# A four-layer graph network on one core: the third layer's scatter columns compared on VectorE instead of GpSimd

### What is the reference?

```
h = relu(layernorm(x))
x = x + L2(h, idx_i=src, idx_j=dst, f_ij=edge_attr_20, rcut_ij=edge_weight, r_ij=edge_attr_3)

# in L2
sj, vj = xs[idx_j], xv[idx_j]                       # gather, 128 + 3*128 channels
u  = r_ij / norm(r_ij);  Yv = Y1_SCALE * u
W  = (shifted_softplus(f_ij @ Wf1 + bf1) @ Wf2 + bf2) * rcut_ij[:, None]
o0a = sj * Y0
o0b = einsum('efi,ei->ef', vj, Yv) / sqrt(3)
ova = sj[:, :, None] * Yv[:, None, :]
ovb = vj * Y0
x_ij = concat(o0a*W, o0b*W, ova*W, ovb*W)           # 8*128 channels used per edge
agg = segment_sum(x_ij, idx_i, num_segments=n)      # scatter
```

### What does the change do?

GpSimd no longer compares `src_col` with the node numbers to make `EN` in the third layer; it goes on making `DT`. VectorE makes the columns: those of groups 0 and 1 ahead of the loop, those of group g + 1 in group g, behind the last product and low half of that group. The wait for the scatter that last read the buffer moves with them; the wait for the second layer's scatter goes, since VectorE has waited for that already.

```
@@ -482,14 +482,6 @@
                     if wait:
                         pool.wait_ge(sem("l2_g_ps"), g * G - G)
                     onehot_T(DT, dst_row, b, g).then_inc(sem("l2_onehots"), 1)
-                    if wait:
-                        pool.wait_ge(sem("l2_scat"), g * G - G)
-                    else:
-                        pool.wait_ge(sem("l1_scat"), T - G + b * G)
-                    for j in range(G):
-                        t = g * G + j
-                        last = pool.tensor_scalar(EN[:, b, j], node_row[:], src_col[:, t:t + 1], None, ALU.is_equal)
-                    last.then_inc(sem("l2_en"), 1)
                 for g in range(NG):
                     both_ends(g, g % 2, g >= 2)
                     if g == 1:
@@ -1489,6 +1481,16 @@
                         message(t, j % 2, not (begin and j < 2))
                         if not (begin and j == 0):
                             low(t - 1, (j - 1) % 2)
+                        if j == 3 and 0 < g < NG - 1:
+                            targets_E(g + 1, 1 - b)
+
+                def targets_E(g, b):
+
+                    if g >= 2:
+                        dve.wait_ge(sem("l2_scat"), g * G - G)
+                    onehot_E(src_col, b, g).then_inc(sem("l2_en"), 1)
+                targets_E(0, 0)
+                targets_E(1, 1)
                 group(0, 0, True, False)
                 group(0, 1, False, False)
                 for i in range(1, NG // 2 - 1):
```

### What did one profiled run look like?

How to read it: one execution, slowest core, us unless ns; L and a number is a source line. 1 busy time by engine, 2 the same in 40 slices (tenths; PEclk the granted TensorE clock), 3 DMA queues, 4 the chain that set the end, 5 groups by cost and what they waited for, 6 DMA issues and landing times.

```text
span 1034.7 us, 13635 instructions
## 1 busy us (share of the span) xinstructions
PE 926.5 (90%) x5072; PEld 718.7 (69%) x5072; DVE 665.7 (64%) x1424; ACT 448.6 (43%) x795; POOL 214.3 (21%) x157
## 2 busy tenths in 40 slices
PE   5649799899995799999999679999999999999995
PEld 3426588688884576767766538888888888888862
DVE  8674778367777688888899656544555454554434
ACT  6325432244542577676666314333333333333321
POOL 1001100234355165675555000000000000000000
PEclk9878887799998899999999989999999999999998
DMA  7003311400000233333333020000000000030000
GB/s 238 17 20 131 120 67 65 154 1 1 1 1 1 83 108 110 104 112 101 113 92 112 1 82 21 11 11 11 11 21 11 11 11 10 11 133 1 1 1 20
DMA packets 26455, 55.04 MB, mean 53 GB/s; under 512 B 4094, under 2 KB 4626, under 8 KB 25366
## 3 DMA queue, kind: packets, MB, share of 16 engines
q1 hardware_dynamic: 26390, 54.18, 16.0%
HBM read 36.85 MB, written 17.32 MB: 52 GB/s over the span
## 4 chain that ended last, share of the span: by engine, by line
PE 77%; DVE 20%; ACT 1%; issue 1%; DMA 0%; POOL 0%; DVEq 0%; SPq 0%
PE PS L752 13%; PE PS L753 13%; PE PS L1038 11%; PE PS L1054 6%; PE PS L1053 6%; PE PS L1055 6%; DVE MSG L1481 4%; PE PS L746 3%; PE PS L857 2%; PE PS L801 2%; DVE U L1473 2%; PE PS L788 1%; PE PS L1041 1%; PE PS L1040 1%; PE PS L802 1%; PE PS L803 1%
## 5 line engine op out<-in xcount | busy, mean ns | idle before, releaser
L752 PE MATMUL PS<-MSG,EN 128*128 128x512 f32 x512 | 205.0, 400 | 18.7 <-DVE MSG L1481 18.2
L753 PE MATMUL PS<-MSG,EN 128*128 128x512 f32 x512 | 200.3, 391 | 0.0
L752 PEld LDWEIGHTS PS<-MSG,EN 128*128 128x128 f32 x512 | 96.2, 188 | 54.7 <-DVE MSG L1481 33.9
L753 PEld LDWEIGHTS PS<-MSG,EN 128*128 128x128 f32 x512 | 96.4, 188 | 19.3 <-issue 0.2
L707 ACT ACTIVATE MSG<-U 128x512 fp32r<-128x512 f32 x64 | 40.5, 632 | 157.1 <-DVE U L1586 157.1
L1581 DVE TENSOR_TENSOR HT<-U,HT 128x512 fp32r<-128x512 f32 x64 | 44.3, 692 | 97.7 <-ACT U L710 97.7
L1053 PE MATMUL PS<-W2S,HT 128*128 128x512 f32 x256 | 99.6, 389 | 0.0
L1054 PE MATMUL PS<-W2S,HT 128*128 128x512 f32 x256 | 99.6, 389 | 0.0
L1055 PE MATMUL PS<-W2S,HT 128*128 128x512 f32 x256 | 99.6, 389 | 0.0
L1581 DVE TENSOR_TENSOR MSG<-U,MSG 128x512 fp32r<-128x512 f32 x64 | 44.3, 693 | 82.5 <-ACT U L710 82.5
L491 POOL TENSOR_SCALAR EN<-node_row,src_col 128x256 fp32r<-128x256 f32 x64 | 79.9, 1263 | 80.1 <-PE PS L753 80.1
(11 more groups left out here) (282 smaller groups left out, 1893.4 us busy)
## 6 DMA issues: line engine op xcount, KB each, us to landing
WN<-l_filter_w SPq DMA_DIRECT2D x64, 256.0 KB, 2.6
l_filter_w<-WN SPq DMA_DIRECT2D x40, 256.0 KB, 2.0
l_filter_w<-U SPq DMA_DIRECT2D x24, 256.0 KB, 2.0
L<-in_ea64T SPq DMA_DIRECT2D x32, 128.0 KB, 2.7
WN<-in_L_WT SPq DMA_DIRECT2D x2, 1024.0 KB, 5.5
LW<-in_L_W1ab SPq DMA_DIRECT2D x1, 2048.0 KB, 7.8
WN<-in_L_W SPq DMA_DIRECT2D x2, 1024.0 KB, 5.2
LW<-in_L_W SPq DMA_DIRECT2D x1, 2048.0 KB, 10.1
```

Of the source, the lines that this page charges most:

```text
L752: pe.matmul(o, lhsT, hi, start=start, stop=False, skip_group_check=skip)
L753: return pe.matmul(o, lhsT, lo, start=False, stop=stop, skip_group_check=skip)
```

### What were the times without the change?

| | before |
|---|---|
| median of three runs | 1036.74 us (1033.84 to 1036.87) |
| the profiled execution's own time | 1036.52 us |
| its span | 1034.7 us |
| TensorE matmul busy | 926.5 us (90%) |
| VectorE busy | 665.7 us (64%) |
| ScalarE busy | 448.6 us (43%) |
| GpSimd busy | 214.3 us (21%) |
| chain that ended last | PE 77%, DVE 20%, ACT 1% |
| GpSimd's `EN` columns (L491) | 64 instructions, 79.9 us, mean 1263 ns |

### What was predicted before the run?

The prediction took VectorE and TensorE in turns to set the pace, VectorE alone in the last sixteen tiles. Its terms, 3 + 4.3 + 0.5 - 4.5 = +3.3 us, led to 1040 us, range 1035 to 1046.

### What happened to the run time?

Run time went up by 1.1%.

The kernel is slower: 1046.5 us (1042.47 to 1049.57) against 1036.4 us before (1033.84 to 1036.87), seven runs each, ratio 1.0108 with a 95% interval of 1.0094 to 1.0122. The profiled execution took 1046.45 us, with a span of 1044.7 us. The single executions of the changed kernel lie up to 7 us apart, so a loop time, which is that of one profiled execution, is less certain than its digits.

The account below looks back on a forecast made before the run.

Parts of the forecast that it names:

- The insertions: Third layer's loop, comparisons added on VectorE: 3 us over ten groups with filter tiles, 4.3 us over four in the last tiles.
- The columns ahead of the loop: Eight columns VectorE makes before the third layer's loop, overlapping the first gather: about 0.5 us added.
- The saving of 4.5 us: Short product in the third layer's loop: without GpSimd's simultaneous writing its long cases go, saving 4 to 5 us.
- The strongest way to the other side: Third layer: VectorE loses more to GpSimd than counted, filter part hides insertions entirely; some 3 us shorter, 1033.5 us.

### Why was the prediction wrong?

The changed kernel took 10.1 us more (1046.5 against 1036.4 us), where the sum of the prediction was 3.3. The main cause is the work put on VectorE: with the columns made in the loop taken out again, the third layer's edge loop fell from 245.3 to 239.4 us, so the fourteen insertions of four comparisons cost 5.9 us of the loop's 8.8 (by the medians of the whole kernel 4.7 us, 1046.5 against 1041.76). The prediction had them at 7.3; it missed because it set a saving against them that did not come. The rest of the 8.8 is 0.7 us for the eight columns made ahead of the first product and about 2.2 us that came with GpSimd's new timing (239.4 - 236.5 - 0.7).

- **The insertions, forecast at 7.3 us (ten with filter tiles around them, 3 us in all, and four at 1.07 us in the last sixteen tiles): the mechanism was right, the size a little high.** They cost 5.9 us, and 5.2 us with GpSimd's `DT` out of the way (241.6 against 236.4 us). Four comparisons take 1.05 us of VectorE, as estimated. Where filter tiles run, the next wait for TensorE, 0.78 us, takes most of it up. Only three stand in the last tiles, not four, and make their tiles 4.08, 4.45 and 4.09 us long instead of 3.23, which is 2.9 us; the other eleven cost the remaining 3.0 us.
- **The columns ahead of the loop, forecast at 0.5 us:** 0.7 us (the first product starts 3.61 us behind the first low half of the table, before 2.89).
- **The saving of 4.5 us is the step that failed.** The last multiplication of a product, called the short product here, takes 0.29 us on VectorE and in some tiles up to 0.78. The prediction took these long cases to come from the `EN` columns that GpSimd would no longer make. (Its sum was also high: eight times the 0.77 - 0.29 us that it quotes are 3.8 us, not 4 to 5.) The seven longest, 0.74 to 0.78 us, had stood beside GpSimd's `DT`, which stays; the trace of before shows one, with `DT` at 446.16 for 3.10 us and the product at 447.75. Fourteen shorter ones, 0.40 to 0.55 us, had stood beside `EN`, and nine of those did go, but others came. Before, `DT` came behind `EN` or behind a filter's low half, and began with the product in seven groups only. Without `EN`, GpSimd is idle when a gather ends, and `DT` starts together with the product that this gather releases and holds up a short product in each of fourteen groups. In five tiles the low half of a late filter, which had waited behind `EN`, now stands beside the short product, and that takes 0.80 to 0.92 us there instead of 0.55. The mean rose from 383 to 413 ns, 2.0 us in 64 tiles, which is about the size of the loss. So instead of -4.5 us GpSimd's part came out at about +2.2. With `DT` also left out of the loop the cases beside it went, and the loop fell by 3.0 us (3.9 from the ninth tile on, where the clock was the same); when `DT` was only shifted behind the product, they went too, but `DT` met the insertions and the loop rose to 258.7 us.
- **No saving of that size was to be had.** Without `EN`, without `DT` and without insertions the loop from its ninth tile on, at the same granted clock of 1.00, took 202.1 us (375.11 to 577.21), before 204.5 (375.91 to 580.42). All of GpSimd's one-hot work together had cost 2.4 us in these 56 of the 64 tiles. No run has `EN` on GpSimd without `DT`, so the share of `EN` alone is not measured.
- **The strongest way to the other side, 1033.5 us,** needed the insertions hidden entirely and the saving as well. The kernel with no insertions and no `DT` came to 1033.83 us; the changed one hid its insertions in part and saved nothing.
- **1.2 us lie outside the loop,** 2.8 less ahead of it and 4.0 more behind it, at other granted clocks of TensorE for the same instructions. From the windows of before (stretch, its length, busy us of PE, PEld, DVE, ACT, POOL with counts, granted clock, DMA share, GB/s), the first tiles of the fourth layer:

```profile
615.40:620.40 5.00, 2.99 (x10) 1.31 (x9) 1.29 (x2) 1.08 (x2) 0.00 (x0) 1.00 0.00 0
620.40:625.40 5.00, 5.00 (x24) 4.13 (x23) 2.00 (x4) 2.06 (x4) 0.00 (x0) 1.00 0.02 3
```

and of the changed kernel, the same distance behind its loop:

```profile
621.40:626.40 5.00, 2.99 (x8) 1.14 (x7) 1.29 (x2) 1.09 (x2) 0.00 (x0) 1.00 0.00 0
626.40:631.40 5.00, 5.00 (x16) 3.91 (x16) 0.00 (x0) 1.00 (x2) 0.00 (x0) 0.66 0.02 3
```

TensorE had been busy for 2.99 of 5 us ahead of it in both, and in one its clock stayed at the upper level (2.4 GHz) and in the other it fell, to 0.66 of it on average over the next 5 us. In the profiles of six changed or cut kernels the part behind the loop took about 458 us in five and 453.9 us in one, before 454.3 us. Each of the five has two stretches of 3.4 us at the lower level (1.2 GHz) that the sixth and the kernel before don't have. The part differs between executions, and nothing here shows that the change brings it about.

That VectorE and GpSimd hold each other up agrees with the Trainium skill, page "SBUF — State Buffer", section "SBUF: two separate sides": the two arbitrate for a pair of ports, and a VectorE operation with two SBUF inputs can be blocked by a GpSimd operation that reads SBUF. The short product has two SBUF inputs, and its stretch from 0.29 to 0.73 us beside `DT` fits. The page lets the winner keep the pair for its whole instruction. Beside the low half of a filter (459.95 for 1.29 us) the trace of the changed kernel agrees: the short product of 460.58 us ended at 461.39, behind it. Beside `DT` it doesn't: the short product that starts at 448.56 us beside `DT` had ended by 449.29, while `DT` went on to 450.02 by the profile, whose spans for GpSimd are rough.

### What carries over to other kernels?

Before a saving is booked for work that leaves an engine, look up which of its instructions stands beside each slow case; another one of the same engine may stand there, and stay. An engine that is relieved doesn't stop meeting the others. Here it started its remaining work at the release, and so in step with whatever the same release starts elsewhere. What is put on an engine that takes turns with the matmuls costs its issue time less the next wait, and where there is no such wait most of it (here 0.86 of 1.05 us).

### What did the runs show of the hardware?

A VectorE comparison of 128x256 took 347 ns alone and 590 ns on average with `DT` shifted so as to run beside it; `DT` itself went from 1564 to 2028 ns. The two engines slow each other: GpSimd's 3.10 us for two `DT` became 4.04, and VectorE's 1.13 us for four columns 2.35. Starting the same GpSimd work later, by one product, made the kernel 11 us slower (1046.5 to 1057.65).
